# Attention output kept by features, with the sums of the softmax inverted after 32x32 block transposes, in a fused attention and quantised-product kernel

### What does this kernel compute?

```python
x1 = layernorm_without_weights(x * s1)
q, k, v = (x1 @ wq.T) * q_dc, (x1 @ wk.T) * k_dc, (x1 @ wv.T) * v_dc * s2      # _dc: demodulation by style
attn = softmax((q @ k.T) * 16 ** -0.5)                                        # per head
y = heads_joined(attn @ v) @ ww.T * w_dc + v @ wu.T * u_dc
scale = maximum(max(abs(y), -1), 1e-12) / 127                                 # per token
y_int = clip(round(y / scale), -127, 127)
out = x + (y_int @ rhs_int) * scale * rhs_scale                               # rhs quantised by column
```

### Which lines change?

- The columns of `v_aug` are laid out so that group 2n has values in the first 16 columns of each head and ones in the other 16, and group 2n+1 the reverse; the order of heads in the groups, of the probabilities and of the stacks' rows follows from it. Two groups together then give a full chunk of 128 features.
- ScalarE copies the accumulator of the first group of a pair twice, once with the sums' rows zeroed (`o_raw`), once with the values' rows zeroed (`den`). VectorE adds the second group into both (`add_second`).
- VectorE inverts the sums: a transpose in blocks of 32x32, two small reciprocals, and a transpose back that repeats each value 16 times (`invert`). One product gives the normalised output by features (`normalise`), which the output product reads directly. The transposes to tokens and back on TensorE, and their copies, go.
- The quantised integers are stored as bfloat16 (except in the last batch), and TensorE transposes them with bfloat16 products.
- The fills have a new order; so does VectorE's work, with x of the batch after next multiplied and measured earlier and the sum with the skip split from the quantisation. x is loaded as soon as TensorE has transposed the x before it. ScalarE rounds the projections one step later, and GpSimd takes the inverse root before the squares.

```diff
...
     ffn = [[("ffn", y, n)] if y >= 0 else [] for n in range(2)]
-    return [[("v", t, 1), ("v", t, 2), ("on", z, 3)],
-            [("v", t, 3), ("xt", a, 0), ("xt", a, 1)],
-            [("ot", z, 0), ("q", a, 0), ("k", a, 0)],
-            [("ot", z, 1), ("on", t, 0), ("q", a, 1)],
-            ffn[0] + [("k", a, 1), ("y", z, 0)],
-            ffn[1] + [("on", t, 1), ("fold", a, 0)],
-            [("yqt", z, 0), ("y", z, 1), ("norms", a, 0)],
-            [("v", a, 0), ("on", t, 2), ("yqt", z, 1)]]
+    return [[("v", t, 1), ("v", t, 2)],
+            [("v", t, 3), ("xt", a, 0), ("xt", a, 1)] + ([("yqt", y, 1)] if y >= 0 else []),
+            [("y", z, 0)] + ffn[0],
+            [("q", a, 0), ("k", a, 0)],
+            [("q", a, 1), ("k", a, 1)],
+            [("y", z, 1)] + ffn[1],
+            [("fold", a, 0), ("norms", a, 0)],
+            [("v", a, 0), ("yqt", z, 0)]]
...
         probs = sb("probs", [P, RING, 4, S])
-        o_t = sb("o_t", [P, G, S])
+        in_half = sb("in_half", [P, 2])
+        o_raw = sb("o_raw", [P, S])
+        den = sb("den", [P, S])
+        den_t = sb("den_t", [P, S])
+        inv_den = sb("inv_den", [P, S // DV, 2])
+        inv_t = den_t
+        HALF_S = S // 2
+        o_n = sb("o_n", [P, 2, S])
...
                     if a + 1 < B:
-                        wait(xt_ready, (a + 1) * 2)
+                        wait(work_ready, USE[("xt", a, 1)] + 1)
                         load_x(a + 1)
...
+            nc.gpsimd.tensor_copy(ident_b[:, :], ident[:, :]).then_inc(unit_ready, 1)
...
                     scale_values(a)
+                    if a + 1 < B:
+                        inverse_root(a + 1)
                     for n in range(4):
                         square(a, n)
                 if y >= 0:
                     add_residual(y)
                     store(y)
-                if a + 1 < B:
-                    inverse_root(a + 1)
...
-            def save_o(group):
-                act.wait_ge(pv_done, KT * (group + 1))
-                if group >= G:
-                    act.wait_ge(work_ready, USE[("on", group // G - 1, group % G)] + 1)
-                nc.scalar.activation(o_t[:, group % G, :], o_acc[:, :], ACT.Copy).then_inc(o_saved, 1)
+            def save_first(pair):
+                act.wait_ge(pv_done, KT * (2 * pair + 1))
+                if pair > 0:
+                    act.wait_ge(o_normed, pair)
+                nc.scalar.activation(o_raw[:, :], o_acc[:, :], ACT.Copy, scale=in_half[:, 0:1])
+                nc.scalar.activation(den[:, :], o_acc[:, :], ACT.Copy, scale=in_half[:, 1:2]).then_inc(o_saved, 1)
...
                 for i in range(SUPER):
                     exponentials(t * ROUNDS + 2 * i)
-                    if i == 0 and t > 0:
-                        save_o(t * G - 1)
-                    if i in (2, 4, 6):
-                        save_o(t * G + i // 2 - 1)
+                    if i in (2, 6):
+                        save_first(2 * t + i // 4)
                     exponentials(t * ROUNDS + 2 * i + 1)
                     if a < B:
-                        if i == 2:
+                        if i == 3:
                             high_part(a, 0)
                             high_part(a, 1)
-                        if i == 3:
+                        if i == 4:
                             high_part(a, 2)
-                        if i == 4:
                             high_part(a, 3)
...
-                nc.vector.tensor_tensor(v_aug[:, k, :, 0:D], both[:, 0:H].rearrange("p (h d) -> p h d", d=D),
-                                        rows[:, 1, :].rearrange("p (h d) -> p h d", d=D), ALU.mult)
+                by_pair = "p (n j e d) -> p n j e d"
+                for e in range(2):
+                    nc.vector.tensor_tensor(
+                        v_aug[:, k, :, e * D:(e + 1) * D].rearrange("p (n e j) d -> p n e j d", e=2, j=4)[:, :, e, :, :],
+                        both[:, 0:H].rearrange(by_pair, e=2, j=4, d=D)[:, :, :, e, :],
+                        rows[:, 1, :].rearrange(by_pair, e=2, j=4, d=D)[:, :, :, e, :], ALU.mult)
...
+            def add_second(pair):
+                dve.wait_ge(pv_done, KT * (2 * pair + 2))
+                dve.wait_ge(o_saved, 2 * pair + 1)
+                nc.vector.scalar_tensor_tensor(den[:, :], o_acc[:, :], in_half[:, 0:1], den[:, :], ALU.mult, ALU.add
+                                               ).then_inc(den_ready, 1)
+                nc.vector.scalar_tensor_tensor(o_raw[:, :], o_acc[:, :], in_half[:, 1:2], o_raw[:, :], ALU.mult, ALU.add
+                                               ).then_inc(o_saved, 1)
+            def invert(pair):
+                dve.wait_ge(den_ready, pair + 1)
+                link(nc.vector.transpose(den_t[:, :], den[:, :]))
+                by_half = den_t[:, :].rearrange("p (b e d) -> p b e d", e=2, d=D)
+                for e in range(2):
+                    last = nc.vector.reciprocal(inv_den[:, :, 1 - e], by_half[:, :, e, 0])
+                link(last)
+                link(nc.vector.transpose(inv_t[:, :].rearrange("p (b e d) -> p b e d", e=2, d=D),
+                                         inv_den[:, :, :].unsqueeze(3).broadcast_to([P, S // DV, 2, D])))
+            def normalise(pair):
+                if pair == 0:
+                    dve.wait_ge(rows_stored, 16)
+                dve.wait_ge(o_saved, 2 * pair + 2)
+                if pair < 2 * B - 1:
+                    nc.vector.tensor_tensor(o_n[:, pair % 2, :], o_raw[:, :], inv_t[:, :], ALU.mult).then_inc(o_normed, 1)
                 else:
+                    for i in range(2):
+                        tokens = slice(i * HALF_S, (i + 1) * HALF_S)
+                        nc.vector.tensor_tensor(o_n[:, pair % 2, tokens], o_raw[:, tokens], inv_t[:, tokens], ALU.mult
+                                                ).then_inc(last_normed, 1)
...
+            def quantise(z, i):
+                two = slice(2 * i, 2 * i + 2)
+                y, scale = y_q[:, two, :], y_scale[:, z % 2, two]
                 link(nc.vector.tensor_reduce(amax[:, two], y, AX.X, ALU.max, apply_absolute_value=True))
                 link(nc.vector.tensor_scalar(scale, amax[:, two], EPS_AMAX, 1.0 / INT8_MAX, ALU.max, ALU.mult))
                 link(nc.vector.reciprocal(y_inv[:, two], scale))
+                if z < B - 1:
+                    for k in range(2):
+                        last = nc.vector.tensor_scalar(y_q[:, 2 * i + k, :], y[:, k, :], y_inv[:, 2 * i + k:2 * i + k + 1],
+                                                       MAGIC, ALU.mult, ALU.add)
+                    link(last)
+                    nc.vector.tensor_scalar(y_int[:, two, :], y, MAGIC, INT8_MAX, ALU.subtract, ALU.min
+                                            ).then_inc(yq_ready, 1)
+                    return
...
                 link(nc.vector.tensor_scalar(y_qt[:, :, 2 * i * P:2 * (i + 1) * P],
-                                             ready("yqt", z, i).rearrange("p (c t) -> p c t", c=HC), MAGIC, None,
-                                             ALU.subtract))
+                                             ready("yqt", z, i).rearrange("p (c t) -> p c t", c=HC), -INT8_MAX, None,
+                                             ALU.max))
...
+            for e in range(2):
+                link(nc.vector.tensor_reduce(in_half[:, e:e + 1], ident[:, :].rearrange("p (j e d) -> p j e d", e=2, d=D)[:, :, e, :],
+                                             AX.XY, ALU.add))
...
                 if t == 0:
                     v_and_skip(t, 0)
-                v_and_skip(t, 1)
-                v_and_skip(t, 2)
-                if t == 0:
+                    v_and_skip(t, 1)
+                    v_and_skip(t, 2)
                     normalise_x(1)
-                if z >= 0:
-                    normalise(z, 3)
+                else:
+                    add_second(2 * z + 1)
+                    v_and_skip(t, 1)
+                    invert(2 * z + 1)
+                    v_and_skip(t, 2)
+                    normalise(2 * z + 1)
                 v_and_skip(t, 3)
...
                 features(a, 0)
                 features(a, 1)
+                if y >= 0:
+                    integers(y, 1)
+                if a + 1 < B:
+                    modulate(a + 1)
+                    measure()
                 if z >= 0:
-                    output_features(z, 0)
+                    add_skip(z, 0)
+                if y >= 0:
+                    product(y, 0)
+                if z >= 0:
+                    quantise(z, 0)
+                if t == 0:
+                    right_features()
                 low_part(a, 0)
                 low_part(a, 1)
+                add_second(2 * t)
+                invert(2 * t)
+                low_part(a, 2)
+                low_part(a, 3)
+                if a + 1 < B:
+                    normalise_x(a + 1)
                 if z >= 0:
-                    output_features(z, 1)
```

(193 more changed lines are left out.)

49 lines of the change are left out of this document (11 added, 38 removed).

### What did one profiled run look like?

The page is one execution under the profiler, slowest core; times in us unless marked ns, Lnnn a source line. Parts: engine busy times, 40 slices in busy tenths (PEclk is TensorE's granted clock), DMA queues, the critical chain, the costliest instruction groups (busy, mean ns, idle before and its releaser), DMA issues.

```text
span 451.1 us, 7790 instructions
## 1 busy us (share of the span) xinstructions
PE 426.6 (95%) x2712; PEld 238.9 (53%) x2712; DVE 245.3 (54%) x566; ACT 294.9 (65%) x343; POOL 107.2 (24%) x114
## 2 busy tenths in 40 slices
PE   8886999899999999899999999999989999999975
PEld 7773555355545555455544555455545555554444
DVE  6545546544575447654675557654673555436225
ACT  3433488768775777668675776668667777578731
POOL 7175111301130124202340123102330123011201
PEclk9696999999999999999999999999999999999989
DMA  5399169506961385118961499219942498102021
GB/s 147 115 134 136 26 160 138 74 1 159 135 82 54 98 204 121 51 37 151 130 108 54 126 133 159 59 37 166 136 86 54 84 139 142 48 0 95 1 93 47
DMA packets 29326, 44.19 MB, mean 98 GB/s; under 512 B 3880, under 2 KB 15144, under 8 KB 29256
## 3 DMA queue, kind: packets, MB, share of 16 engines
q1 hardware_dynamic: 27040, 38.31, 48.5%
q0 software_dynamic: 1040, 3.70, 2.5%
q10 hardware_dynamic: 1200, 1.59, 2.3%
HBM read 14.17 MB, written 4.25 MB: 41 GB/s over the span
## 4 chain that ended last, share of the span: by engine, by line
PE 81%; DVE 8%; DMA 5%; issue 2%; ACT 2%; SPq 1%; ACTq 0%; DVEq 0%
PE o_acc L1037 23%; PE scores L1023 16%; PE work L1088 11%; PE work L1065 9%; PE work L1000 8%; PE work L1162 5%; PE work L1076 3%; DMA k_stack<-parts 2%; PE work L1202 2%; ACT probs L529 2%; DMA o_t<-in_L_cond_k_weight_dram 1%; DVE o_t L767 1%; DVE amax L763 1%; DVE o_t L760 1%; SPq L266 1%
## 5 line engine op out<-in xcount | busy, mean ns | idle before, releaser
L529 ACT ACTIVATE probs<-scores 128x1024 f32<-128x1024 f32 x256 | 247.8, 1024 | 101.9 <-PE scores L1023 101.9
L1037 PE MATMUL o_acc<-probs,v_aug 128*32 128x512 f32 x1024 | 123.3, 598 | 0.2 <-ACT probs L529 0.2
L1023 PE MATMUL scores<-q_stack,k_stack 50*128 50x512 f32 x512 | 95.9, 449 | 7.9 <-DMA k_stack<-parts 2.8
L410 POOL TENSOR_TENSOR squares<-parts 128x512 bf16<-128x512 f32 x30 | 31.2, 1042 | 218.2 <-ACT parts L513 218.2
L1023 PEld LDWEIGHTS scores<-q_stack,k_stack 50*128 50x128 f32 x512 | 39.3, 185 | 80.2 <-ACT probs L529 58.7
L1037 PEld LDWEIGHTS o_acc<-probs,v_aug 128*32 128x32 f32 x1024 | 26.6, 109 | 61.6 <-issue 56.7
L1088 PE MATMUL work<-vs_w,x_t 128*128 128x512 f32 x192 | 52.8, 419 | 0.0
L1065 PE MATMUL work<-x_t,qk_w 128*128 128x512 f32 x168 | 44.5, 406 | 0.2 <-DVEq L642 0.2
L1088 PEld LDWEIGHTS work<-vs_w,x_t 128*128 128x128 f32 x192 | 35.8, 196 | 13.3 <-issue 6.1
L671 DVE TENSOR_TENSOR v_aug<-work,rows 128x256 f32<-128x256 f32 x32 | 13.6, 425 | 47.4 <-PE work L1088 47.4
L418 POOL TENSOR_TENSOR res<-res,x_res 128x512 f32<-128x512 f32 x15 | 19.1, 1276 | 74.4 <-DVEq L796 74.4
(11 more groups left out here) (158 smaller groups left out, 434.6 us busy)
## 6 DMA issues: line engine op xcount, KB each, us to landing
q_stack<-parts SPq DMA_DIRECT2D x96, 128.0 KB, 5.1
k_stack<-parts SPq DMA_DIRECT2D x88, 128.0 KB, 7.0
x_res<-in_x_dram SPq DMA_DIRECT2D x8, 512.0 KB, 4.4
x_sb<-in_x_dram SPq DMA_DIRECT2D x7, 512.0 KB, 3.6
out_dram<-res POOLq DMA_DIRECT2D x7, 512.0 KB, 6.4
rows<-rows_dram SPq DMA_DIRECT2D x7, 384.0 KB, 3.3
rows<-in_cond_dram SPq DMA_DIRECT2D x8, 128.0 KB, 3.6
k_stack<-parts ACTq DMA_DIRECT2D x8, 128.0 KB, 9.7
```

Source lines behind the costliest of these rows:

```text
L410: nc.gpsimd.tensor_tensor(squares[:, n, :], parts[:, n, 0, :], parts[:, n, 0, :], ALU.mult).then_inc(squares_ready, 1)
L529: nc.scalar.activation(probs[:, r % RING, pair:pair + 2, :], scores[:, pair:pair + 2, :], ACT.Exp).then_inc(exp_done, 1)
L1023: last = nc.tensor.matmul(scores[:, 2 * (u % 2) + e, :], k_stack[top:top + ROWS, t % 2, 2 * g + u % 2, kt * P:(kt + 1) * P], q_stack[top:t ...
L1037: last = nc.tensor.matmul(o_acc[DV * j:DV * (j + 1), :], v_aug[:, kt, 4 * g + j, :], probs[:, r % RING, j, :], start=(kt == 0), stop=(kt = ...
```

### How fast was the old version?

| | before |
|---|---|
| time, median of 3 | 450.7 us (449.62 to 451.81) |
| profiled execution: its own time, its span | 452.9 us, 451.1 us |
| TensorE matmul busy | 426.6 us (95%), 2712 instructions |
| VectorE busy | 245.3 us (54%), 566 instructions |
| ScalarE busy | 294.9 us (65%), 343 instructions |
| GpSimd busy | 107.2 us (24%) |
| mean granted TensorE clock | 0.976 of full speed |

### Faster or slower?

Faster: a run takes 3.2% less time than it did.

The changed kernel takes 0.968 of the time of the kernel before (95% interval 0.965 to 0.971). That is 14.4 us of 450.8. The ratio leaves out two of the changed kernel's six executions (442.0 and 444.7 us), which took over 1.5% longer than its fastest (434.9 us); the median over all six is 438.2 us, 12.6 less than before. The profiled execution took 438.6 us, its span is 436.7 us.

What follows compares the result with a forecast made beforehand. TensorE was taken as the limit: six full batches give 18 us, the first 1.3, the last 2, the end even; 451 less 21 or 22 gives 429 us, range 421 to 440.

Steps and rivals of the forecast that it cites:

- the six middle batches: The six full batches between the first and the last: 18 us gained, from about 3 us a batch.
- the first batch: The first of eight batches loses only 12 transposes: 1.3 us gained.
- about 3 us a batch, nearly all of it on the path: TensorE's queue per batch: 24 transposes go, 2.6 us, and eight integer transposes become bfloat16 products, a gain of 0.35 us.
- shrink or grow: TensorE's idle time, 1.1 us in a stretch of 50 us, may change either way with the new order.
- The last batch and the end: Last batch, no projections to fill steps, ScalarE's exponentials begin to limit: 2 us gained; the end after the last group even.
- VectorE's bill: VectorE per batch: some 9 us of new work against some 4 us that go; about 34 us busy in 47 fits.
- the way to the other side: VectorE's late sums and late freed banks hold TensorE up by over 3 us a batch: near 456 us; slower 0.08.

### Why the prediction came out as it did

The direction and the cause were right, and the time, 438.2 us, lies near the upper end of the range of 421 to 440 us. The size was too large: some 21 to 22 us were forecast, 14.4 came. In the two profiled executions the six middle batches gave 3.7 us less than forecast, and the first batch 4.0 us less; the smaller terms come to 0.8 us more.

**The main cause is the transposes that left TensorE's queue.** With 20 transposes a batch given back to the changed kernel, in its new order, the six middle batches took 297.7 us instead of 284.6, against 298.8 before: the gain was gone (profiled execution 451.7 us, median 459.4). With 18 of 24 left out of the kernel before, in its old order, that kernel took 439.4 us, 12.0 us less. So most of the gain does not hang on the new order of the fills or of VectorE's work. The bfloat16 integers, the new order and the earlier load of x were not tried one by one.

**Term that was too large: "about 3 us a batch, nearly all of it on the path".** The six middle batches gave 2.38 us each, 14.3 in all where 18 were forecast. Most of the shortfall is not waiting: TensorE's busy time in them fell by 15.5 us instead of 18, and its idle time rose by 1.3 us. The forecast took it that the work that stays takes as long in the new order, and gave no reason. The parts that went have about the size that it gave them: each transpose given back cost 0.10 us (0.109 in the forecast), and four transposes of integers as bfloat16 products take 0.24 us in the fill behind the norms. But some of what stays takes longer at its new place: from its start to that of the next group, the integer product takes 0.53 us twice a batch where it took 0.36 and 0.45, and the scores behind the products for the norms take 0.81 us where they took 0.67. Why they do was not tried.

**What the waits did.** The forecast let the 1.1 us of idle time per stretch "shrink or grow". It grew by 0.2 us a batch, because two larger shifts almost cancel. Behind the norms of the next batch stands a chain of 2.9 us: TensorE transposes the norms, VectorE works out a flag, three engines branch on it, and the first scores wait. The fill that covered this chain lost 0.63 us in transposes, and the wait grew from 0.35 to 1.07 us a batch; that these transposes stood in front of just that wait could be read from the chain of before. In return the wait for the norms themselves, 0.7 us a batch before, is gone in the new order. Without the branch the changed kernel took 431.1 us, 0.953 of the time of before instead of 0.968: 6.6 us lie in this test.

**Term with the wrong sign: the first batch, -1.3 us forecast, +2.7 us measured.** TensorE's idle time in it rose from 2.4 to 4.1 us, and its busy time from 49.7 to 50.7 us although 12 transposes went. In the new order the third step of this batch has only four transposes to fill it (0.65 us), and ScalarE does two copies there, where it did one, besides its exponentials. TensorE waits 1.46 us, and after that it runs at the lower of its two clocks for a while. TensorE's instructions of the changed kernel around it (start, duration, what, idle before):

```profile
57.26 0.65 PE L1034 MATMUL work<-ident,res 128*128 128x128 f32 x4
58.96 0.50 PE L1059 MATMUL scores<-q_stack,k_stack 50*128 50x512 f32 x2 [1.05 <-ACT probs L540]
59.88 0.49 PE L1059 MATMUL scores<-q_stack,k_stack 50*128 50x512 f32 x2 [0.41 <-ACT probs L540]
60.30 3.02 PE L1073 MATMUL o_acc<-probs,v_aug 128*32 128x512 f32 x16
63.25 1.22 PE L1059 MATMUL scores<-q_stack,k_stack 50*128 50x512 f32 x4
```

The 16 products take 3.02 us instead of 1.92, and the scores 1.22 instead of 0.73. With twelve products put into that step of a kernel without the test the clock stayed at 1.00, but they took 2.8 us, longer than the wait that they filled, and the whole time did not change (430.0 and 431.1 us).

**Smaller terms.** The last batch and the end gave 1.5 us; 2 were forecast for the batch and none for the end. The time to the first scores was 1.3 us shorter in the two profiled executions (35.18 after 36.49), which was not forecast. It need not come from the change: the kernel before with 18 transposes a batch left out, its start untouched, came to its first scores at 35.06 us.

**VectorE's bill was right.** Its block transposes took 0.71 us (0.7 forecast), its sums 0.75 us, and it is busy 36.5 us in 50, which is 34.8 in a batch of 47.6 (34 of 47 forecast). The rival, the way to the other side, VectorE holding TensorE up by over 3 us a batch at the accumulator and the banks, did not happen: TensorE waited for VectorE's queue 0.9 us in all six middle batches.

### What carries over to other kernels?

Work taken from the limiting engine counts in full only where the engine would have gone straight on: follow the chain from the end of each fill that is shortened to the next instruction that waits, and subtract what the fill was covering. Here a test on which three engines branch waited behind such a cover. Price the work that stays as well: in a new order it need not take as long as before. An emptied step can also cost twice, by the wait and by a lower clock after it.

### What did the runs show of the hardware?

- Eight transposes (0.87 us) put ahead of TensorE's taken branch cost some 23 us in all, over 3 us a batch: gaps of 1.25 to 2.30 us stood in six of seven batches after the same 13th product behind the branch, with no releaser in the trace. Without the branch the same transposes cost 6.4 us and no gap stood. So the gaps need the branch; what TensorE ran out of there, and whether the longer program or the shifted timing brought it out, no run separates.
- The Trainium skill, page "Runtime: NRT & Kernel Launch", section "Instruction fetch mechanics", says that a taken branch breaks the sequential prefetch of instructions and that a target outside the window has to be fetched first. The vanishing of the gaps without the branch agrees with it; whether the target lay outside the window, and the fetch itself, is in no view here, and the gap stands 4 scores and 13 products behind the branch, not at it.
- The times of the kernels with the branch and the new order scatter: 434.9 to 444.7 us for the changed kernel, 451.7 to 464.2 us with 20 transposes given back. Three kernels without the branch stay within 428.6 to 432.5, 429.6 to 431.2 and 437.2 to 438.0 us. The kernel before has the branch too and stays within 449.6 to 452.3 us, so the branch alone does not explain the scatter, and no trace here does.
- Waits of 1.46 us in one step were followed by 16 products in 3.02 us instead of 1.92, with a granted clock of 0.72 on average over 6 us; in the trace with the step filled the clock was 1.00. The single waits of some 1.07 us at the first scores of the middle batches left it at 1.00.
